# Two stacked graph layers, 16 graphs: separate tables for the step of the last graph, its neighbour's output normalisation in the drain step, and three pieces of work on other engines

**Profile.** The page is one execution under the profiler, slowest core; times in us unless marked ns, Lnnn a source line. Parts: engine busy times, 40 slices in busy tenths (PEclk is TensorE's granted clock), DMA queues, the critical chain, the costliest instruction groups (busy, mean ns, idle before and its releaser), DMA issues.

```text
span 1518.4 us, 29684 instructions
## 1 busy us (share of the span) xinstructions
PE 1472.7 (97%) x10129; PEld 1117.0 (74%) x10129; DVE 1255.4 (83%) x3876; ACT 1077.3 (71%) x2430; POOL 359.5 (24%) x322
## 2 busy tenths in 40 slices
PE   7999999999999999999999999999999999999986
PEld 5567777777777777777777777777777777777765
DVE  7978988889798887988889798888988889788855
ACT  5768667786767868667786767868667686767733
POOL 1014113131221313113231231313212231131301
PEclk9999999999999999999999999999999999999998
DMA  4211010110102011010110102011010110100100
GB/s 155 72 44 43 29 44 29 58 43 29 58 15 72 29 57 44 29 45 29 58 43 29 51 22 73 29 54 47 29 44 29 58 43 29 45 28 29 29 15 14
DMA packets 45204, 65.35 MB, mean 43 GB/s; under 512 B 3584, under 2 KB 23680, under 8 KB 45056
## 3 DMA queue, kind: packets, MB, share of 16 engines
q1 hardware_dynamic: 45056, 63.46, 13.4%
HBM read 55.06 MB, written 8.39 MB: 42 GB/s over the span
## 4 chain that ended last, share of the span: by engine, by line
PE 54%; DVE 24%; issue 12%; ACT 8%; DMA 1%; POOL 0%; SPq 0%; ACTq 0%; DVEq 0%; POOLq 0%
PE turned_bank L706 10%; PE job_bank L514 9%; DVE probs L994 9%; PE job_bank L515 8%; PE job_bank L516 8%; PE score_bank L696 8%; PE out_bank L732 8%; ACT probs L877 2%; ACT x L852 2%; DVE y L1101 2%; DVE y L1095 2%; ACT turned L885 2%; DVE stats L1105 1%; DVE x_lo L1012 1%; DVE q_lo L1012 1%
## 5 line engine op out<-in xcount | busy, mean ns | idle before, releaser
L877 ACT ACTIVATE probs<-probs,exp_bias 128x512 f32<-128x512 f32 x512 | 372.1, 727 | 146.8 <-DVE exp_bias L977 141.9
L977 DVE CUSTOM_DVE_ANT_0 probs<-score_bank,column_bias,row_neg_scale 128x512 f32<-128x512 f32 x512 | 381.6, 745 | 82.9 <-issue 81.4
L994 DVE SCALAR_TENSOR_TENSOR probs<-probs,row_inv,edge_row 128x512 f32<-128x512 f32 x512 | 415.5, 812 | 0.0
L885 ACT ACTIVATE turned<-turned_bank 128x512 f32<-128x512 f32 x512 | 301.5, 589 | 117.9 <-PE turned_bank L706 117.7
L706 PE MATMUL turned_bank<-ident,probs 128*128 128x128 f32 x2048 | 320.8, 280 | 17.1 <-ACT turned L885 15.9
L706 PEld LDWEIGHTS turned_bank<-ident,probs 128*128 128x128 f32 x2048 | 229.3, 141 | 132.7 <-issue 96.9
L1182 POOL TENSOR_TENSOR edge_row<-edge_row,adj_row 128x512 f32<-128x512 f32 x64 | 94.7, 1481 | 509.0 <-ACT edge_row L829 509.0
L732 PE MATMUL out_bank<-turned,value 128*64 128x256 f32 x1536 | 186.9, 385 | 0.0
L732 PEld LDWEIGHTS out_bank<-turned,value 128*64 128x64 f32 x1536 | 101.7, 136 | 61.3 <-issue 10.4
L514 PE MATMUL job_bank<-hop_hi,edge_hi 128*128 128x258 f32 (+1 forms) x480 | 139.3, 290 | 0.0
L516 PE MATMUL job_bank<-hop_hi,edge_lo 128*128 128x258 f32 (+1 forms) x480 | 135.7, 283 | 0.0
(11 more groups left out here) (184 smaller groups left out, 3107.4 us busy)
## 6 DMA issues: line engine op xcount, KB each, us to landing
adj_row<-in_adj_dram SPq DMA_DIRECT2D x16, 1024.0 KB, 6.6
adj_t<-in_adj_t_dram SPq DMA_DIRECT2D x64, 256.0 KB, 2.7
x_turned<-in_x_t_dram SPq DMA_DIRECT2D x16, 512.0 KB, 4.4
mix<-in_x_dram SPq DMA_DIRECT2D x16, 512.0 KB, 3.9
out_dram<-y SPq DMA_DIRECT2D x15, 512.0 KB, 3.1
adj_t<-in_L_gnn_W_qkv_dram SPq DMA_DIRECT2D x2, 512.0 KB, 6.1
mask_in<-in_nodemask_dram SPq DMA_DIRECT2D x16, 64.0 KB, 4.2
edge<-in_L_gnn_W_qkv_dram SPq DMA_DIRECT2D x1, 512.0 KB, 8.4
```

What stands on the lines that cost most here:

```text
L877: nc.scalar.activation(half, half, ACT.Exp, bias=exp_bias[:, u % 2:u % 2 + 1], scale=-1.0, accum_out=row_sum[:, i:i + 1]).then_inc(exp_wri ...
L885: nc.scalar.activation(turned[:, u % 2, :, i * P:(i + 1) * P], turned_bank[u % 2][:, :].rearrange("p (j i) -> p j i", j=NT), ACT.Copy).the ...
L977: nc.vector.tensor_tensor_reduce(out=unit_probs(s, u), in0=unit_scores(s, u)[:, :], in1=column_bias[:, :], scale=row_neg_scale[:, i:i + 1] ...
L994: nc.vector.scalar_tensor_tensor(out=unit_probs(s - back, u), in0=unit_probs(s - back, u), scalar=row_inv[:, i:i + 1], in1=edge_row[:, til ...
```

**Starting point.**

| what | value |
|---|---|
| median of three runs | 1520.49 us |
| profiled execution: time / span | 1520.15 us / 1518.4 us |
| TensorE busy (matmuls) | 1472.7 us, 97% of the span |
| VectorE busy | 1255.4 us, 83% |
| ScalarE busy | 1077.3 us, 71% |
| GpSimd busy | 359.5 us, 24% |
| granted TensorE clock, mean | 0.995 of full speed |
| chain of waits, shares of the span | PE 54%, DVE 24%, issue 12%, ACT 8%, DMA 1% |

**Computes.**

```python
# layer 0: 8 heads of 64, dots is 512x512 for each head
attn = softmax(q @ k.T * scale) * 0.33 + 0.33 * adj + 0.33 * exp(-adj)
x = layernorm(x + concat(attn @ v) @ W_out + b_out)
# layer 1: one learned transition matrix, three hops
e = leaky_relu(sj[None, :] + si[:, None] + ab, 0.2)      # from x @ Wv
alpha = adj * exp(e)
T = alpha / (alpha.sum(-1) + 1e-12)
H = x @ Wk[0] + T @ (x @ Wk[1]) + T @ T @ (x @ Wk[2]) + bk.sum(0)
x = layernorm(x + relu(H))
```

**Change tried.** The step of the last graph (FINAL) gets tables of its own. `FINAL_JOBS` holds the jobs of the two tables used so far, in the same order; `FINAL_SIDE` likewise, without `("normalize1", 0)` in slot 31, the output normalisation of the graph before. LAST does it, as `normalize_before`, in slot 2 behind `head_half`. In LAST the four `diffuse2` jobs are taken ahead of both `hop1_split` jobs on VectorE, where two of the four stood between them; the copies of the hop-1 products out of PSUM go from ScalarE to VectorE; and the low part of the last `alpha_split` goes from GpSimd to VectorE.

```diff
+FINAL_JOBS = [
...
+FINAL_SIDE = [
+    (0, "edge_exp", 2), (3, "edge_exp", 3), (3, "edge_mask", 2), (5, "edge_sum", 2), (5, "head_split", 3),
+    (6, "edge_mask", 3), (7, "stats0", 0), (7, "stats0", 1), (8, "edge_sum", 3), (8, "moments0", 0),
+    (9, "keep_value", 0), (10, "normalize0", 0), (16, "head_split", 0), (17, "edge_score", 0),
+    (17, "edge_score", 1), (17, "edge_score", 2), (17, "alpha_exp", 0), (18, "alpha_exp", 1),
+    (18, "edge_score", 3), (18, "alpha_exp", 2), (18, "alpha_exp", 3), (20, "alpha_split", 0),
+    (20, "alpha_split", 1), (21, "alpha_split", 2), (22, "alpha_split", 3), (23, "head_split", 1),
+    (25, "hop1_split", 0), (25, "hop1_split", 1), (28, "moments1", 0), (29, "head_split", 2)]
+
+
 LAST_JOBS = [
     (3, "out_product", 0), (6.25, "out_product", 1), (9.75, "x1_transpose", 0), (10.5, "x1_transpose", 1),
     (10.5, "hop0", 0), (11.5, "hop0", 1), (11.75, "hop0", 2), (11.75, "hop0", 3), (13.75, "hop12", 0),
     (14.75, "source_score", 0), (15.25, "hop12", 1), (20.75, "hop12", 2), (21, "hop12", 3),
-    (22.25, "diffuse2", 0), (22.75, "diffuse2", 1), (24.25, "diffuse2", 2), (24.75, "diffuse2", 3),
-    (25.65, "diffuse1", 0), (26.15, "diffuse1", 1), (27.15, "diffuse1", 2), (28.4, "diffuse1", 3)]
+    (23.5, "diffuse2", 0), (24, "diffuse2", 1), (24.5, "diffuse2", 2), (25.5, "diffuse2", 3),
+    (28, "diffuse1", 0), (28, "diffuse1", 1), (28, "diffuse1", 2), (28.4, "diffuse1", 3)]
 
 LAST_SIDE = [
-    (2, "head_half", 0), (6, "stats0", 0), (6, "head_half", 1), (9, "stats0", 1), (9, "moments0", 0),
-    (9, "normalize0", 0), (11, "edge_score", 0), (13, "edge_score", 1), (13, "alpha_exp", 0),
+    (2, "head_half", 0), (2, "normalize_before", 0), (6, "stats0", 0), (6, "head_half", 1), (9, "stats0", 1),
+    (9, "moments0", 0), (9, "normalize0", 0), (11, "edge_score", 0), (13, "edge_score", 1), (13, "alpha_exp", 0),
     (16, "alpha_split", 0), (17, "alpha_exp", 1), (17, "edge_score", 2), (17, "edge_score", 3),
     (18, "alpha_exp", 2), (19, "alpha_split", 1), (19, "alpha_exp", 3), (20, "alpha_split", 2),
-    (22, "alpha_split", 3), (23, "hop1_split", 0), (25, "hop1_split", 1), (30, "moments1", 0),
+    (22, "alpha_split", 3), (26, "hop1_split", 0), (27, "hop1_split", 1), (30, "moments1", 0),
     (31, "normalize1", 0)]
 
 SPLITS = ("x_split", "query", "key", "x1_transpose", "hop12", "head_split", "head_half", "hop1_split")
@@ -102,6 +120,8 @@
     def __init__(self, layer0, layer1, following, first=False, last=False):
         if first or last:
             jobs, side = (FIRST_JOBS, FIRST_SIDE) if first else (LAST_JOBS, LAST_SIDE)
+        elif layer0 and not following:
+            jobs, side = FINAL_JOBS, FINAL_SIDE
         else:
             jobs = (LAYER0_JOBS if layer0 else []) + (LAYER1_JOBS if layer1 else []) + (NEXT_JOBS if following else [])
             side = (LAYER0_SIDE if layer0 else []) + (LAYER1_SIDE if layer1 else []) + (NEXT_SIDE if following else [])
@@ -802,7 +822,7 @@
                         job_done.wait(act, s, 0)
                     elif plan.layer1:
                         job_done.wait(act, s, plan.order["out_product", 1] + 1)
-                if name == "hop12":
+                if name == "hop12" and not plan.last:
                     nc.scalar.activation(hop1[:, index, :], bank[plan.bank[name, index]][:, 0:D], ACT.Copy)
                 if name in ("query", "key"):
                     if index >= 2:
@@ -860,6 +880,12 @@
                             last.then_inc(last_rows[t], 1)
                     if not plan.last:
                         last.then_inc(out_written.sem, 1)
+                elif name == "normalize_before":
+                    shift1_written.wait(act, s, 1, back=1)
+                    for t in range(NT):
+                        last = nc.scalar.activation(y[:, t, :], y[:, t, :], ACT.Identity, bias=shift1[:, t:t + 1],
+                                                    scale=rstd1[:, t:t + 1])
+                    last.then_inc(out_written.sem, 1)
                 elif name == "keep_value":
                     value_written.wait(act, s, NT)
                     nc.scalar.activation(last_value[:, :, :], value[:, :, (HEADS - 2) * DH:HD], ACT.Copy
@@ -1009,6 +1035,8 @@
 
                 high_written.wait(dve, s, plan.split[name, index] + 1)
                 high, low = parts(name, index)
+                if name == "hop12" and plan.last:
+                    nc.vector.tensor_copy(hop1[:, index, :], bank[plan.bank[name, index]][:, 0:D])
                 nc.vector.tensor_tensor(low, whole(plan, name, index), f32(high), ALU.subtract
                                         ).then_inc(split_written.sem, 1)
 
@@ -1040,6 +1068,12 @@
                         adj_loaded[index].wait(dve, s, 1, 16, back=1)
                         nc.vector.tensor_tensor(weights, weights, adj_t[:, index, :], ALU.mult
                                                 ).then_inc(alpha_written.sem, 1)
+                elif name == "alpha_split":
+                    if plan.last and index == NT - 1:
+                        edge_high.wait(dve, s, NT)
+                        edge_split.wait(dve, s, NT - 1)
+                        nc.vector.tensor_tensor(edge_lo[:, index, :], edge[:, index, :], f32(edge_hi[:, index, :]),
+                                                ALU.subtract).then_inc(edge_split.sem, 1)
                 elif name == "att_product":
                     b = bank[plan.bank[name, index]]
                     job_done.wait(dve, s, plan.order[name, index] + 1)
@@ -1181,7 +1215,7 @@
                             edge_exp_written.wait(pool, g, index + 1)
                             nc.gpsimd.tensor_tensor(tile, tile, adj_row[:, index, :], ALU.add
                                                     ).then_inc(edge_summed.sem, 1)
-                        elif name == "alpha_split":
+                        elif name == "alpha_split" and not (plan.last and index == NT - 1):
                             weights = edge[:, index, :]
                             edge_high.wait(pool, s, index + 1)
                             nc.gpsimd.tensor_tensor(edge_lo[:, index, :], weights, f32(edge_hi[:, index, :]), ALU.subtract
```

More of the change, by code:

```diff
@@ L63 @@
     (30, "edge_exp", 1), (31, "edge_mask", 1)]
+FINAL_JOBS = [
+    (0, "value", 0), (0, "value", 1), (2.75, "value", 2), (4.5, "query", 1), (6.25, "key", 1),
+    (6.25, "out_product", 0), (6.5, "out_product", 1), (7, "value", 3), (8.5, "query", 2), (8.75, "key", 2),
[5 rows of a table added]
+FINAL_SIDE = [
[6 more added lines that the diff above has]
+    (25, "hop1_split", 0), (25, "hop1_split", 1), (28, "moments1", 0), (29, "head_split", 2)]
 LAST_JOBS = [
```

**After the run.** New time over old: 0.9963, so close to no change.

The changed kernel takes 1515.95 us, the median of eight runs (1513.07 to 1517.98), where the kernel before took 1521.11 us in eight runs of the same comparison. The ratio is 0.9963 with a 95% interval of 0.9952 to 0.9974: 0.37% faster. Single runs of either kernel scatter over 4 to 5 us, so parts of a gain of 5 us are read from the traces, one of each kernel, and the times only bear them out.

A forecast was written before the change was run, and what follows sets the result against it. TensorE bounds 15 steps, but the change acts only in the drain, where TensorE waits for ScalarE and VectorE. Gains of 2.0 + 1.4 + 1.5 + 0.2 = 5.1 us gave 1515.4 us, range 1513.6 to 1517.6.

The forecast's parts named there:

- The normalisation: At the start of LAST on ScalarE: moving the output normalisation behind `head_half` takes 2.0 us off the path.
- The order of the splits: At `hop1_split` in the drain: with all four `diffuse2` jobs ahead, VectorE's two 0.70 us waits go, 1.4 us.
- The clock: TensorE behind both drain gaps: shorter gaps may hold its clock, up to 1.5 and 1.3 us; about half counted, 1.5 us.
- The small parts: In the drain: copies on VectorE and the low part taken from GpSimd gain little, 0.2 us.
- The way to the other side: In the drain: normalisation delays second weighing by 2.1 us, hop copies cost more than splits win; about 1521.5 us, slower 0.03.

**Why the prediction was right, and where it missed.**

The cause of the gain is two waits taken out of the drain, the step LAST, where nothing else fills the engines. One was in VectorE's order: it now takes all four tiles of the first hop sum ahead of both splits of that sum, which is worth 2.75 us in the traces, about half of it through TensorE's clock. The other was ScalarE's output normalisation of the graph before, which stood ahead of the last exponent and so of the first weighing (the product of the attention weights with the values); moving it brings that weighing 1.75 us forward. With the old order alone put back the kernel took 1519.38 us, with the normalisation alone put back 1517.44 us, and with both put back 1521.3 us, where the changed kernel takes 1515.95 and the one before 1521.1 to 1521.6.

- **The normalisation, 2.0 us expected: right in kind, a little less.** Its four tiles keep ScalarE busy for 2.06 us, but counted from the same instruction of VectorE the first weighing comes 1.75 us earlier. Once it is gone, the last exponent starts at 1456.39 us, right behind VectorE's read of its bias, which starts at 1456.27 us: that it waits for this bias is read from the order of the two, and no run tests it.
- **The order of the splits, 1.4 us expected: right.** The prediction counted two waits of VectorE, 0.70 us each, for the high parts of the sum. With the old order put back, and TensorE kept at work in the pause so that its clock held, the stretch from the first `alpha_sum` (the start of VectorE's work on the first hop sum) to the last statistics took 12.35 us against 10.95.
- **The clock, 1.5 us expected for two gaps together: the sum came out, the shares did not.** The prediction counted about half of what a held clock could give, up to 1.5 us at the first weighing and up to 1.3 us in the second hop; no row was given for the 1.3. In the second hop it held, which is worth 1.49 us (13.84 us with the old order, 12.35 with the same order and the pause filled). At the first weighing it did not hold: the pause shrank from 4.09 to 2.35 us, but from the first weighing to the second it still took 9.18 us, where it had taken 9.03. With ten products in that pause the clock stayed at 1.00, this piece took 7.54 us and the kernel 1513.85 us. So a shorter pause was not enough there, and a filled one was. Yet the shorter pause may have given something: in the two other traces with the long pause, those with the normalisation back, this piece took 9.92 and 10.07 us, and in the other three with the pause at 2.34 us 9.05 to 9.08. How much it gives on average is open.
- **The small parts, 0.2 us: right in size.** The copies of the hop-1 products went to VectorE, and so did one low part from GpSimd. Together they gave 0.21 us in the trace, and alone 1521.3 us against 1521.6, a ratio of 1.000 (0.9991 to 1.001). TensorE's pause ahead of the first hop shrank from 1.12 to 0.93 us, while its wait ahead of the next tile, for a low part on GpSimd, stayed (0.64 us before, 0.63 after).
- **The way to the other side** was the moved normalisation holding up the second weighing, and the copies holding up VectorE's products with the adjacency. The ScalarE copies behind the normalisation ended 0.7 us ahead of that weighing, both with the change and with the first pause filled, and the second of those products ended 22.96 us after the start of the second weighing where it had ended 23.17 after it, so neither came about.

By stages the trace gives 1.75 - 0.15 + 0.21 + 2.75 = 4.56 us, where -0.15 is 9.03 - 9.18, the piece whose clock did not recover. The spans differ by 4.7 us and the medians by 5.2. That the expected sum of 5.1 us came so near the medians is in part luck: it spread the clock's part over two gaps where the clock held at one, and the traces, stage by stage, give about half a microsecond less.

**What to carry to other kernels.**

In a drain an engine that works in order should take everything that releases another engine before anything that merely has to be done: the normalisation cost nothing under a product, and the two low parts of the splits cost 1.4 us less behind the four sums than among them. Price a pause of TensorE with the clock behind it: of 2.9 us that the old order lost, half came after the pause was over. A pause that can't be removed can be filled; ten products of no use took 1.7 us off in the trace and 2.1 us off the median, with intervals that overlap.

**What the runs showed of the hardware.**

The clock's fall is not set by the pause alone, and it can come late. Behind the first pause of the changed kernel it fell with the weighing already at work (the window from 1457 us reads 0.85, the weighing starts at 1457.83), and with VectorE's old order put back it fell about 1.3 us after TensorE had resumed the second hop. In the kernel before, it fell inside both pauses: the windows from 1459 and from 1503 us, of 1 us each, read 0.67 and 0.86, which is 0.34 and 0.72 us at 1.00 and the rest at 0.50, and TensorE resumed at 1459.69 and 1504.03. A pause of 2.93 us ahead of the second hop, without the eight idle-time products, left it at 1.00 in one trace, while with pauses of 1.91 and 1.92 us inside that hop it fell in three others. In the trace with the pause of 2.93 us it fell to 0.50 at 1482 us, in a part that no edit touched and where the other seven traces take 29.0 to 29.3 us for the stretch; here it took 30.25. Falls that come and go, by about a microsecond each, are one source of scatter that these traces show.

The granted clock had two values in full windows, 1.00 and 0.50; readings between, such as 0.85, fall in windows where it changed. The Trainium skill, "TensorE: Matmul & The Clock Gate", section "Part 1: The HAM clock gate", gives two states of the gate, half and full rate. The traces of this kernel on one core agree.

VectorE's products with the adjacency take two durations. The timeline of the kernel after:

```profile
1486.70 0.69 DVE L1069 TENSOR_TENSOR edge<-edge,adj_t 128x512 f32<-128x512 f32 x1 [3.17 <-ACT edge L861]
...
1488.13 1.28 POOL L1221 TENSOR_TENSOR edge_lo<-edge,edge_hi 128x512 fp32r<-128x512 f32 x1 [11.56 <-ACT edge_hi L868]
...
1488.64 1.33 DVE L1069 TENSOR_TENSOR edge<-edge,adj_t 128x512 f32<-128x512 f32 x1
```

The first took 0.69 us by itself; the second began while GpSimd was at its low part and took 1.33 us, ending 0.56 us behind GpSimd's end at 1489.41. In the kernel before, it began 0.48 us after GpSimd's start and ended 0.55 us behind its end; in the changed kernel it began 0.51 us after. So it ended earlier only as GpSimd did, by 0.2 us counted from the second weighing. VectorE's low part of a hop product, which reads one of its two inputs from PSUM, took 0.41 us under the same GpSimd instruction, as it had just before it. The Trainium skill, "SBUF — State Buffer", section "SBUF: two separate sides", says that a VectorE instruction with two SBUF inputs contends with a GpSimd instruction that reads SBUF, and that the one which comes second is blocked until the other ends. The trace fits: if the 1.33 us are waiting until GpSimd's end and then work, they are 0.77 and 0.56 us, and the second is no more than the 0.69 of the product by itself.
